# Second tile of the selective scans: two of four B rows multiplied on GpSimd in 80 units

**Trace summary.** One profiled execution on the slowest core, in us unless ns is written; L12 is line 12 of the kernel. 1 busy time (PEld: TensorE's weight loads), 2 busy tenths in 40 slices (PEclk: granted clock), 3 DMA queues, 4 the chain that ended last, 5 costly groups with the idle time before them and its releaser, 6 DMA issues. The chain is left out here.

```text
span 3319.8 us, 33319 instructions; the slowest of 8 cores (3314.9 to 3319.8 us)
## 1 busy us (share of the span) xinstructions
PE 2544.5 (77%) x8064; PEld 1174.3 (35%) x8064; DVE 2863.2 (86%) x3323; ACT 2406.9 (73%) x3384; POOL 2077.7 (63%) x1461
## 2 busy tenths in 40 slices
PE   7999996488888868886756777776667767767768
PEld 3544454144444432222212222343123444444322
DVE  5999997789899818998877988998789999999968
ACT  5999996255656647987766888886668888888843
POOL 5999896144444447987755666996137555555743
PEclk9999997699999989997768999998789999998989
DMA  3222220333333324553326430003000000000138
GB/s 99 77 74 80 75 74 18 89 96 99 103 100 100 92 69 124 170 146 110 98 59 89 67 57 19 14 15 113 20 16 6 7 7 8 7 8 6 38 104 221
DMA packets 178910, 230.17 MB, mean 69 GB/s; under 512 B 41853, under 2 KB 91581, under 8 KB 176578
## 3 DMA queue, kind: packets, MB, share of 16 engines
q1 hardware_dynamic: 178722, 228.05, 26.4%
HBM read 124.74 MB, written 103.25 MB: 69 GB/s over the span
## 5 line engine op out<-in xcount | busy, mean ns | idle before, releaser
L2145 POOL TENSOR_TENSOR d_hc<-d_h,d_hc 128x512 f32<-128x512 f32 (+2 forms) x384 | 626.0, 1630 | 423.0 <-DVE d_h L2200 378.6
L2200 DVE TENSOR_TENSOR_SCAN d_h<-d_da,d_h,d_b_ps 128x512 f32<-128x512 f32 x680 | 841.2, 1267 | 17.7 <-issue 10.3
L2271 ACT ACTIVATE d_da<-d_dt,d_zero,d_a 128x512 f32<-128x512 f32 x704 | 515.7, 807 | 0.4
L2186 DVE TENSOR_TENSOR d_b_ps<-d_b_ps,d_du 128x1024 f32<-128x1024 f32 x352 | 425.8, 1210 | 70.1 <-PE d_b_ps L2365 53.8
L2405 PE MATMUL d_y_ps<-d_hc,d_ident 128*128 128x256 f32 (+1 forms) x1280 | 469.0, 491 | 10.5 <-POOL d_hc L2145 8.4
L299 POOL TENSOR_TENSOR a_qk<-a_qk,a_prod 128x512 f32<-128x512 f32 x264 | 336.3, 1274 | 49.8 <-ACT a_prod L530 30.7
L2365 PE MATMUL d_b_ps<-d_bcs,d_sel 128*64 128x512 bf16 (+1 forms) x960 | 235.3, 404 | 137.5 <-DVE d_h L2200 136.8
L2126 POOL TENSOR_TENSOR d_du<-d_dt,d_u 128x512 f32<-128x512 f32 x176 | 248.4, 1411 | 140.8 <-ACT d_dt L2262 77.7
L2351 PE MATMUL d_raw_ps<-d_dts,d_w_dt 128*64 128x512 f32 (+1 forms) x480 | 207.8, 671 | 165.6 <-ACT d_dt L2262 143.6
L2282 ACT COPY d_hc<-d_c_ps 128x512 f32<-128x512 f32 (+2 forms) x320 | 239.4, 748 | 105.2 <-PE d_c_ps L2365 104.5
L349 DVE SCALAR_TENSOR_TENSOR a_acc_ps<-a_raw,a_wdw,a_acc_ps 128x512 f32<-128x512 f32 x462 | 309.6, 746 | 0.0
(11 more groups left out here) (228 smaller groups left out, 5200.5 us busy)
## 6 DMA issues: line engine op xcount, KB each, us to landing
b_raw<-v SPq DMA_DIRECT2D x64, 288.0 KB, 6.3
a_x_in<-in_x SPq DMA_DIRECT2D x32, 384.0 KB, 3.8
x<-a_x SPq DMA_DIRECT2D x32, 384.0 KB, 3.0
v<-a_v_raw SPq DMA_DIRECT2D x32, 384.0 KB, 4.4
b_x<-x SPq DMA_DIRECT2D x32, 384.0 KB, 5.0
x<-b_x SPq DMA_DIRECT2D x32, 384.0 KB, 3.6
y<-b_y SPq DMA_DIRECT2D x32, 384.0 KB, 3.1
c_y<-y SPq DMA_DIRECT2D x32, 384.0 KB
```

The source lines that it names most:

```text
L2145: nc.gpsimd.tensor_tensor(c, states, c, ALU.mult).then_inc(hc_ready, 1)
L2186: nc.vector.tensor_tensor(b_ps[:, n], b_ps[:, n], du[x.p][:].unsqueeze(1).broadcast_to([LANES, 2, UNIT]), ALU.mult).then_inc(dbu_ready, 1)
L2200: nc.vector.tensor_tensor_scan(x.run(h[x.p][:, n]), x.run(da[x.p][:, n]), x.run(b_ps[:, n]), initial, ALU.mult, ALU.add).then_inc(scanned, 1)
L2271: nc.scalar.activation(da[x.p][:, n], dt[x.n % DT_DEPTH][:], ACT.Exp, scale=a[:, o:o + 1], bias=zero[:, 0:1]).then_inc(da_ready, 1)
```

**Starting point.**

| what | before |
|---|---|
| profiled execution, time | 3321.59 us |
| its span on the slowest core | 3319.8 us |
| busy share of the span: TensorE, VectorE, ScalarE, GpSimd | 77%, 86%, 73%, 63% |
| DMA, mean over the span | 69 GB/s |
| second tile, first to last product of du and B | 2300.7 to about 3190 us |
| busy in the 400 us from 2600 to 3000 (columns): TensorE, VectorE, ScalarE, GpSimd | 281.32, 386.60, 335.10, 218.46 us |
| DMA share there | 2 to 3% |
| GpSimd product of 128x1024 in SBUF, at 2498.62 us | 2.36 us |
| 12 units without output, from 2308.82 to 2416.95 us | 9.0 us each |

**Reference program.**

```python
x_dbl = jnp.einsum('kcd,bkdl->bkcl', x_proj_w, xs)       # 4 directions
dts, Bv, Cv = jnp.split(x_dbl, [R, R + N], axis=2)       # R = 12, N = 4 states
dt = jax.nn.softplus(jnp.einsum('kdr,bkrl->bkdl', dt_proj_w, dts) + dt_proj_b[None, :, :, None])
A = -jnp.exp(A_log)
def step(h, inp):
    dt_t, u_t, B_t, C_t = inp
    dA = jnp.exp(dt_t[..., None] * A)
    h = dA * h + dt_t[..., None] * B_t[:, :, None, :] * u_t[..., None]
    y = jnp.einsum('bkdn,bkn->bkd', h, C_t)
    return (h, y)
_, ys = jax.lax.scan(step, h0, xs)                       # over L = 128 * 128 positions
```

**Change tried.** In the 64 column units of the second tile and in its 16 units without an output (80 units in all) the B rows of states 2 and 3 no longer pass through TensorE. The third stage stores the B and C rows in fp32 (`bc`) beside the parts it stored already; for the column passes the first tile turns these rows together with the dt rows. A DMA then loads two rows of 512 values and broadcasts them over the 128 lanes (`bt`, six buffers, issued four units ahead), and GpSimd multiplies them in place by du. The two PSUM banks that this leaves free take the decays of states 2 and 3, in one buffer: the decay of a state is written after the scan of the same state in the unit before. VectorE makes one product instead of two in these units, and TensorE spreads two B rows instead of four. The buffers for turning share their memory with `bt`.

```diff
@@ -1381,6 +1381,7 @@
                              u_back[p][LANES - P:P, ROWS - hi:ROWS - lo, :].rearrange("c r w -> c (r w)")).then_inc(u_stored[p], DMA)
                 sp.wait_ge(xd_evac, k.c + 1)
                 sp.dma_start(d["dts"][:, b, :, px], xd[p][NBC:NBC + NDT, own]).then_inc(u_stored[p], DMA)
+                sp.dma_start(d["bc"][:, px], xd[p][0:NBC, own]).then_inc(u_stored[p], DMA)
 
             def store_parts(k):
                 lo, hi = 1 if k.is_first else 0, 1 if k.is_last else ROWS
...
@@ -1822,6 +1825,9 @@
         if self.both and self.columns:
             self.halves = [(slice(0, BOTH_WAYS), 0), (slice(BOTH_WAYS, LANES), OUT_H)]
 
+        self.pool_b = tile == 1 and (self.columns or not self.has_y)
+        self.spreads = BY_DVE if self.pool_b else STATES
+
         self.clears_hc = self.both and not self.columns and OUT_UNITS <= k < OUT_UNITS + 2
 
     def of_u(self, x):
...
@@ -1965,13 +1979,22 @@
 
         def bcs_turn_out(m):
 
-            return turn_out[m % 2][:].bitcast(BF16)[:, 0:L // SIDES // BCS_STEPS]
+            return turn_out[m % 2][0:2 * 3 * SIDES * 2 * STATES].bitcast(BF16)[:, 0:L // SIDES // BCS_STEPS]
 
         def walk(body):
 
             for n, x in enumerate(ALL):
                 near = [ALL[m] if 0 <= m < len(ALL) and ALL[m].tile == x.tile else None for m in (n - 1, n + 1, n + 2, n + 3)]
                 body(near[0], x, near[1], near[2], near[3])
+
+        SHARED = [x for x in ALL if x.pool_b]
+
+        def bt_of(x):
+            return bt[:, x.shared % BT_DEPTH]
+
+        def da_of(x, n):
+
+            return b_ps[:, n] if x.pool_b and n >= BY_DVE else da[x.p][:, n]
 
         def c_of(x, q):
 
...
@@ -2010,11 +2033,30 @@
                         rows = d["bcs_rows"][:, 2 * STATES * direction:2 * STATES * (direction + 1), k * UNIT:k * UNIT + UNIT]
                     sp.dma_start(bcs[x.bcs_slot][ROW_RANK * i:ROW_RANK * (i + 1), :], rows).then_inc(bcs_loaded[x.bcs_slot], DMA)
 
+            def load_bt(x):
+
+                if x.shared >= BT_DEPTH:
+                    sp.wait_ge(scanned, (SHARED[x.shared - BT_DEPTH].n + 1) * STATES)
+                if x.columns:
+                    s, at = divmod(x.k * UNIT, STRETCH)
+                    first = DTS_ROWS + BY_POOL * (2 * s + x.direction // 2)
+                    rows = d["dts_turned"][first:first + BY_POOL, at:at + UNIT]
+                else:
+                    first = 2 * STATES * x.direction + BY_DVE
+                    rows = d["bc"][first:first + BY_POOL, x.k * UNIT:x.k * UNIT + UNIT]
+                sp.dma_start(bt_of(x), rows.unsqueeze(0).broadcast_to([LANES, BY_POOL, UNIT])
+                             ).then_inc(bt_loaded[x.shared % BT_DEPTH], DMA)
+
             def load_dts_to_turn(s, e):
                 strip = WW // SEGMENTS
                 at = RANK * (2 * s + e)
                 rows = d["dts"][2 * e + 1, 0].rearrange("r (h w) -> r h w", w=WW)[:, :, s * strip:(s + 1) * strip]
                 sp.dma_start(turn_in[at:at + RANK, :].rearrange("p (h w) -> p h w", w=strip),
+                             rows).then_inc(turn_loaded, DMA)
+                at = DTS_ROWS + BY_POOL * (2 * s + e)
+                row = 2 * STATES * (2 * e + 1) + BY_DVE
+                rows = d["bc"][row:row + BY_POOL].rearrange("r (h w) -> r h w", w=WW)[:, :, s * strip:(s + 1) * strip]
+                sp.dma_start(turn_in[at:at + BY_POOL, :].rearrange("p (h w) -> p h w", w=strip),
                              rows).then_inc(turn_loaded, DMA)
 
             def load_bcs_to_turn(s, part, e):
...
@@ -2092,9 +2134,11 @@
                     sp.wait_ge(raw_ready, x.n + 1)
                     load_dts(ALL[x.n + DTS_DEPTH])
                 if x.n + BCS_DEPTH < len(ALL):
-                    sp.wait_ge(b_ready, (x.n + 1) * STATES)
+                    sp.wait_ge(b_ready, x.spread + x.spreads)
                     sp.wait_ge(c_ready, x.gives_after * 2)
                     load_bcs(ALL[x.n + BCS_DEPTH])
+                if x.n + BT_AHEAD < len(ALL) and ALL[x.n + BT_AHEAD].pool_b:
+                    load_bt(ALL[x.n + BT_AHEAD])
                 n = x.n - TILE_START - 1
                 if 0 <= n < OUT_UNITS:
                     sp.wait_ge(final_taken, n + 1)
...
@@ -2123,8 +2167,15 @@
                 pool.wait_ge(dt_ready, x.n + 1)
                 if x.n >= 2:
                     pool.wait_ge(dbu_ready, (x.n - 1) * 2)
+                    pool.wait_ge(bt_ready, ALL[x.n - 1].shared)
                 nc.gpsimd.tensor_tensor(x.shaped(du[x.p][:]), x.shaped(dt[x.n % DT_DEPTH][:]), x.of_u(u),
                                         ALU.mult).then_inc(du_ready, 1)
+
+            def times_bt(x):
+                pool.wait_ge(bt_loaded[x.shared % BT_DEPTH], (x.shared // BT_DEPTH + 1) * DMA)
+                pool.wait_ge(du_ready, x.n + 1)
+                nc.gpsimd.tensor_tensor(bt_of(x), bt_of(x), du[x.p][:].unsqueeze(1).broadcast_to([LANES, BY_POOL, UNIT]),
+                                        ALU.mult).then_inc(bt_ready, 1)
 
             def times_c(x, q):
                 n = slice(2 * q, 2 * q + 2)
...
@@ -2180,14 +2235,20 @@
             nc.vector.tensor_copy(sel[:], sel32[:]).then_inc(sel_ready, 1)
 
             def times_b(x, q):
+                if x.pool_b and q:
+                    return
                 n = slice(2 * q, 2 * q + 2)
-                dve.wait_ge(b_ready, x.n * STATES + 2 * q + 2)
+                dve.wait_ge(b_ready, x.spread + 2 * q + 2)
                 dve.wait_ge(du_ready, x.n + 1)
                 nc.vector.tensor_tensor(b_ps[:, n], b_ps[:, n], du[x.p][:].unsqueeze(1).broadcast_to([LANES, 2, UNIT]),
-                                        ALU.mult).then_inc(dbu_ready, 1)
+                                        ALU.mult).then_inc(dbu_ready, 2 if x.pool_b else 1)
 
             def scan(x, n):
-                dve.wait_ge(dbu_ready, x.n * 2 + n // 2 + 1)
+                by_pool = x.pool_b and n >= BY_DVE
+                if by_pool:
+                    dve.wait_ge(bt_ready, x.shared + 1)
+                else:
+                    dve.wait_ge(dbu_ready, x.n * 2 + n // 2 + 1)
                 dve.wait_ge(da_ready, x.n * STATES + n + 1)
                 if n == 0 and x.n >= 2:
 
...
@@ -2197,7 +2258,7 @@
                     dve.wait_ge(scanned, (x.n - 1) * STATES + n + 1)
                     end = 0 if x.reverse else UNIT - 1
                     initial = h[1 - x.p][:, n, end:end + 1]
-                nc.vector.tensor_tensor_scan(x.run(h[x.p][:, n]), x.run(da[x.p][:, n]), x.run(b_ps[:, n]), initial,
+                nc.vector.tensor_tensor_scan(x.run(h[x.p][:, n]), x.run(da_of(x, n)), x.run(bt_of(x)[:, n - BY_DVE] if by_pool else b_ps[:, n]), initial,
                                              ALU.mult, ALU.add).then_inc(scanned, 1)
 
             def begin_y(x):
...
@@ -2265,10 +2326,12 @@
 
             def decay(x, n):
                 act.wait_ge(dt_ready, x.n + 1)
-                if x.n >= 2:
+                if x.pool_b and n >= BY_DVE:
+                    act.wait_ge(scanned, (x.n - 1) * STATES + n + 1)
+                elif x.n >= 2:
                     act.wait_ge(scanned, (x.n - 1) * STATES)
                 o = x.o * STATES + n
-                nc.scalar.activation(da[x.p][:, n], dt[x.n % DT_DEPTH][:], ACT.Exp, scale=a[:, o:o + 1],
+                nc.scalar.activation(da_of(x, n), dt[x.n % DT_DEPTH][:], ACT.Exp, scale=a[:, o:o + 1],
                                      bias=zero[:, 0:1]).then_inc(da_ready, 1)
 
             def copy_c(x, q):
...
@@ -2425,8 +2488,9 @@
                     spread_b(x, 0)
                     spread_b(x, 1)
                     raw_dt(after)
-                spread_b(x, 2)
-                spread_b(x, 3)
+                if not x.pool_b:
+                    spread_b(x, 2)
+                    spread_b(x, 3)
                 spread_c(x, 0)
                 if before:
                     sum_y(before, 0)
...
```

**Estimate beforehand.** The prediction took ScalarE's chain to bound column units at 7.0 us; gains of 22 us there and 24 us in units without output, less 2 us for the boundary between passes, gave 3281 us, range 3255 to 3314.

**Outcome.** New time over old: 1.0023, so close to no change.

The changed kernel takes 3335.59 us (median of 11 runs), the kernel before 3326.48 us beside it: a ratio of 1.0023, 95% interval 1.0012 to 1.0033. It is slower, by a little. Nearly 3% had been in reach by VectorE's count alone (an estimate: 80 products of 1.21 us), and 1.3% was forecast. Some executions of every kernel are disturbed and take longer, and the ratios leave them out, so ratios are compared and not medians.

The account below looks back on a forecast made before the run.

Parts of the forecast that it names:

- A column unit takes 7.0 us, by ScalarE's chain: Column passes: ScalarE's work and wait for raw rates give 6.9 us, taken as 7.0 us a unit; 22 us gained.
- VectorE's product of 1.21 us goes, and others are close: Column units: one VectorE product of 1.21 us removed; VectorE alone would allow about 6.2 us, but other engines are close.
- GpSimd comes to 6.4 us a unit and is not the limit: Column units: GpSimd's work with the added product of 2.36 us sums to 6.4 us, under the 7.0 us taken.
- Units without an output gain 24 us: Sixteen units without output: the wait for late B rows goes, 9.0 us becomes 7.4 to 7.6 us; 24 us gained.
- The extra turning is off the chain: Extra stores of B and C rows and extra turning: claimed to be off the chain, with no time counted for them.
- 512 KB of DMA a unit has room: Changed units: 512 KB of added DMA a unit, for which the nearly idle queues were said to have room.
- The way to the other side that was named: Column units: single decay bank makes ScalarE and VectorE take turns, 7.6 us a unit, 17 us lost; kernel about 3330 us.

**Why the prediction was wrong.**

A gain of 44 us was forecast, to 3281 us; the kernel took 3335.59 us against 3326.48 us before, ratio 1.0023. The main cause is TensorE's clock in the 64 column units (a unit is 512 positions of one scan direction). The change takes two of four B spreads per unit from TensorE, the matmuls that copy a B row to all 128 lanes. Its granted clock fell there from 0.93 to 0.77: its sums for y and the B rows behind them ran in part at the lower of its two levels (1.2 instead of 2.4 GHz), and ScalarE and VectorE wait for their results. A column unit went from 7.34 to 7.72 us, 21 to 26 us lost on each core. With twelve idle matmuls per pair of units added where TensorE waits, and nothing else, the clock was 1.00, a unit took 7.16 us and the kernel 0.71% less than before the change. The same idle matmuls in the kernel before made it no faster (7.46 us a unit). Behind each of 25 waits of 2.13 or 2.34 us for ScalarE's copy of y (partial sums of the output, which TensorE then adds on), the first two y sums took 1.19 us; in the kernel before, behind 26 of 27 waits of 1.27 to 1.91 us, they took 0.67 us. The Trainium skill, "TensorE: Matmul & The Clock Gate", section "HAM oscillation — how this bites in real kernels", describes TensorE falling back to half rate during waits and starting the next work cold; by that rule, the trace agrees for the changed kernel, while the shorter waits of the kernel before were mostly not followed by slow work.

The result lies 55 us above the forecast. On core 1, the slowest in the profiled execution, the columns came out 47 us worse than forecast (22 us of gain counted, 24.7 us of loss measured), the first 32 units of the scans 10 us and the units without an output 5 us; gains elsewhere took a few us back. The loss in the first 32 units probably decides that the total lies above the kernel before: the four cores that did not have it ended 2 to 5 us earlier than the slowest core had before. The totals don't show it, as the kernel without the extra turning of B rows can't be told from either (ratio 1.0011, 0.9962 to 1.0061).

Point by point:

- "A column unit takes 7.0 us, by ScalarE's chain": wrong, 7.72 us. This is the step that failed: ScalarE's waits for TensorE. The forecast counted ScalarE's work and its wait for the raw rates (the matmul between its two softplus), 0.75 us a unit, and took that as fixed. It left out the waits for y sums and C spreads, 21.8 us of 400 before the change, with which ScalarE's time was already full there: 397.7 of 400 us. In the changed kernel ScalarE worked 322.4 of 400 us, waited 41.4 us for the raw rates as before, and 34.4 us for y sums and C spreads, 398.2 us in all. Nothing in the forecast let TensorE become slower. The limit as such was right: with the idle matmuls added, ScalarE's work and waits for TensorE fill 398 of 400 us, at 7.16 us a unit. So at least 36 of the 47 us are the clock's; the idle matmuls cost something themselves.
- "VectorE's product of 1.21 us goes, and others are close": right. VectorE fell from 97% to 78% busy and was no longer the limit.
- "GpSimd comes to 6.4 us a unit and is not the limit": right. It was busy 327.7 of 400 us, 6.3 us in each unit, and with nearly all of its new product left out the unit still took 7.65 us.
- "Units without an output gain 24 us": nearly. The middle ones took 7.67 us where 7.4 to 7.6 was counted, and the sixteen gained 19 us. With the columns put back alone the kernel took 3313.31 us, ratio 0.9945 (0.9924 to 0.9966).
- "The extra turning is off the chain": wrong on some cores, a term put at nothing. ScalarE waited up to 5.1 us for the extra strided loads before its first turn, and cores lost up to 10.2 us in the first 32 units. Without the extra loads and turning no core lost over 2 us there. The extra store of the stage before stayed in that kernel, so it is off the chain, as forecast.
- "512 KB of DMA a unit has room": right, the DMA share rose from 3% to 29% and no wait for these loads shows in the columns.
- The way to the other side that was named gave about the right time (3330 us) and unit (7.6 us) by luck: it blamed the single bank of a decay, which would make ScalarE wait for scans. ScalarE waited for no scan in the column stretch, neither in the changed kernel nor with the idle matmuls added.

What stays open: why the clock falls as far as it does. TensorE's two stops per pair of units grew from 1.5 and 1.7 us to 2.0 and 2.2 us when the spreads left, which fits, but no run gave back the spreads alone. It is not the amount of work: with the decays of all four states in SBUF, as before the change, TensorE was busy only 254.6 of 400 us and the clock was 0.90. There the stop for the copy of y was as long as in the changed kernel (2.3 us), and slow y sums followed it too, but the stop before the raw rates was gone (0.9 us in total instead of 51.3).

**What to carry to other kernels.**

Work taken off TensorE where it already waits can slow the matmuls that stay. Look at the granted clock of the stretch and at what stands in TensorE's queue behind each wait: if the limiting engine waits for the last item of that queue, price the queue at both levels of the clock. A few idle matmuls into a free bank test it in one run. Before naming the next limit, add up all waits of that engine, not only the largest: ScalarE's work and waits filled its time before the change, so a unit could get shorter only by what these waits gave up. And a load added to a step done once per stage is off the chain only if no engine in the steady loop waits for that step.

**What was not expected of the hardware.**

A scan with both inputs in SBUF and a GpSimd instruction over SBUF slow each other: two scans took 5.03 us beside GpSimd and 2.44 us with GpSimd idle for most of the time, and a GpSimd product of 1.27 us took 2.19 us. With one input in PSUM the scan took 1.27 us, with GpSimd busy 218 or 328 of 400 us. The Trainium skill, "SBUF — State Buffer", section "SBUF: two separate sides", states that VectorE instructions with two SBUF inputs and GpSimd instructions that read SBUF take turns on a shared pair of ports; by that rule, the trace agrees, by the times above. With the decays in PSUM the changed kernel avoids this; with them in SBUF a column unit took 8.51 us.

The amount of TensorE's work did not order the clock: 286.3 us busy in 400 gave 0.77, 254.6 us gave 0.90, 281.3 us gave 0.93.
